# Attention score products over 128 rows, with one query stack per head

### What does this kernel compute?

```python
qkv = jnp.einsum('bysd,ed->byse', x, w_qkv) + b_qkv
qkv = qkv.reshape(B, S, NUM_HEADS, 3 * HEAD_DIM).transpose(0, 2, 1, 3)
q, k, v = jnp.split(qkv, 3, axis=-1)
logits = jnp.einsum('bhqd,bhkd->bhqk', q, k) / math.sqrt(HEAD_DIM)
attn = jax.nn.softmax(logits, axis=-1)
vals = jnp.einsum('bhqk,bhkd->bhqd', attn, v)
return jnp.einsum('bse,oe->bso', vals.transpose(0, 2, 1, 3).reshape(B, S, EMBED_DIM), w_out) + b_out
```

### Which lines change?

`qstack` gets two slots per pair, one for each head. A head's queries lie in its 64 rows of its own slot, and the other 64 rows stay zero. Both kinds of score products now contract over all 128 rows of the pair's key stack. The row of the maxima is moved by four DMAs of one row instead of two of two rows. The larger stack takes room, so two of the convolution's temporaries (`coarse`'s second half and `fine`) are placed in rooms that already exist.

```diff
--- before.py
+++ after.py
@@ -177,7 +177,7 @@
     EARLY = 10
     SIZES = (2, 0, 1)
 
-    def __init__(self, ctx, nc, taps, size_rooms, whole_rooms):
+    def __init__(self, ctx, nc, taps, coarse_room, size_rooms, whole_rooms):
         def sb(name, shape):
             return ctx.enter_context(nc.sbuf_tensor("k_" + name, shape, F32))
 
@@ -197,8 +197,8 @@
         self.q = sb("q", [P, self.GROUPS, 4, LA])
         self.pz, self.sines = sb("pz", [P, LB, self.HC]), sb("sines", [P, LB, self.HC])
 
-        coarse, fine = sb("coarse", [P, 2, LB, self.HC]), sb("fine", [P, LB, self.HC])
-        self.angles = [coarse[:, 0, :, :], coarse[:, 1, :, :], self.sines[:, :, :], self.pz[:, :, :]]
+        coarse, fine = sb("coarse", [P, LB, self.HC]), by_step(taps)
+        self.angles = [coarse[:, :, :], by_step(coarse_room), self.sines[:, :, :], self.pz[:, :, :]]
         self.sizes = [*(by_step(room) for room in size_rooms), fine[:, :, :]]
         whole = self.q[:, :, :, :].rearrange("p g j a -> p (g j a)").rearrange("p (k b c) -> p k b c", k=2, b=LB)
         self.whole = [by_step(whole_rooms[0]), whole[:, 0, :, :], whole[:, 1, :, :], by_step(whole_rooms[1])]
@@ -468,7 +468,7 @@
         qk_hi = sb("qk_hi", [P, TILES, S], F32R)
         qk_lo = sb("qk_lo", [P, TILES, S], F32R)
         vones = sb("vones", [P, NJ, NH, 2 * HD])
-        qstack = sb("qstack", [P, PAIRS, S], F32R)
+        qstack = sb("qstack", [P, 2 * PAIRS, S], F32R)
         kstack = sb("kstack", [P, PAIRS, S], F32R)
         maxima = sb("maxima", [P, NJ, NH])
         negmax = sb("negmax", [QUADS, 2, S], F32R)
@@ -505,7 +505,7 @@
             return min(UNITS, LAG + 2 * n + (BURST if n > SINES_BEFORE else 0))
 
         staged = nc.dram_tensor("staged", (2, 2, 3, P, S), F32).ap()
-        tables = TapTables(ctx, nc, late,
+        tables = TapTables(ctx, nc, late, projections.room[:, 4:6, :, :].rearrange("p a h e -> p (a h e)"),
                            [tile[:, :, :].rearrange("p m s -> p (m s)").bitcast(F32) for tile in (qk_hi, qk_lo)],
                            [ap.rearrange("p a s -> p (a s)") for ap in (probs[:, RING - 1, :, :], valsT[:, :, :])])
         bqk = tables.bias
@@ -518,7 +518,7 @@
             for h in range(2):
                 for k in places:
                     at = 64 * h + HD * k
-                    eng.dma_start(stack[at:at + HD, 0, :].bitcast(F32), tile[h:h + 8 * HD - 7:8, m, :].bitcast(F32))\
+                    eng.dma_start(stack[at:at + HD, h if stack is qstack else 0, :].bitcast(F32), tile[h:h + 8 * HD - 7:8, m, :].bitcast(F32))\
                        .then_inc(stacked[0], 16)
 
         def fetch(eng, half, first):
@@ -526,7 +526,10 @@
             for which, stack in enumerate((qstack, kstack)):
                 rows = staged[half, which].rearrange("s (e g h) t -> h (s e) g t", g=4, h=2)
                 for h in range(2):
-                    eng.dma_start(stack[64 * h:64 * h + ROWS, 4 * half + first:4 * half + 4, :].bitcast(F32),
+                    pairs = slice(4 * half + first, 4 * half + 4)
+                    if stack is qstack:
+                        pairs = slice(2 * pairs.start + h, 2 * pairs.stop, 2)
+                    eng.dma_start(stack[64 * h:64 * h + ROWS, pairs, :].bitcast(F32),
                                   rows[h, :, first:, :]).then_inc(stacked[half + 1], 16)
 
         def wait_values(eng, n):
@@ -571,7 +574,7 @@
                                         (qk_hi, 1, 0), (qk_lo, 1, 1), (qk_hi, 1, 2)):
                 sp.dma_start(staged[1, which, slot], part(source, 2 + which)).then_inc(staged_in[1], 16)
             sp.wait_ge(staged_in[1], 6 * 16)
-            sp.wait_ge(shifted[0], 2 * 16)
+            sp.wait_ge(shifted[0], 4 * 16)
             fetch(sp, 1, 0)
             sp.dma_start(wout[:, :, :], w["wout4"].rearrange("(g p) n -> p g n", p=P)).then_inc(late_in, 16)
             sp.dma_start(bo[:, :], w["bo"].partition_broadcast(P)).then_inc(late_in, 16)
@@ -620,13 +623,13 @@
             def shift_rows(g):
                 act.wait_ge(max_full, g + 1)
                 if g >= 2:
-                    act.wait_ge(shifted[g - 2], 2 * 16)
+                    act.wait_ge(shifted[g - 2], 4 * 16)
                 act.activation(negmax[:, g % 2, :], heads[0:4, g % 2, :], ACT.Copy, scale=-1.0).then_inc(max_done, 1)
                 act.wait_ge(max_done, g + 1)
-                for p in range(2):
-                    act.dma_start(qstack[ROWS:ROWS + 65:64, 2 * g + p, :].bitcast(F32),
-                                  negmax[2 * p:2 * p + 2, g % 2, :].bitcast(F32))\
-                       .then_inc(shifted[g], 16)
+                for head in range(4):
+                    row = ROWS + 64 * (head % 2)
+                    act.dma_start(qstack[row:row + 1, 4 * g + head, :].bitcast(F32),
+                                  negmax[head:head + 1, g % 2, :].bitcast(F32)).then_inc(shifted[g], 16)
 
             def exps(n, pair):
                 for i in (2 * pair, 2 * pair + 1):
@@ -746,9 +749,8 @@
                 if t == 0:
                     pe.wait_ge(stacked[(p > 0) + (p > 3)], (12 if p == 0 else 4) * 16)
                 for j in range(2):
-                    rows = slice(64 * j, 64 * (j + 1))
-                    mm = pe.matmul(unit_buffer(u)[:, j, :], qstack[rows, p, t * P:(t + 1) * P],
-                                   kstack[rows, p, :], start=True, stop=True)
+                    mm = pe.matmul(unit_buffer(u)[:, j, :], qstack[:, 2 * p + j, t * P:(t + 1) * P],
+                                   kstack[:, p, :], start=True, stop=True)
                 mm.then_inc(score_full, 1)
 
             def maxima_of(g):
@@ -764,9 +766,9 @@
             def scoresT_of(n, pair):
                 g, t = n // NJ, n % NJ
                 if t == 0 and pair == 0:
-                    pe.wait_ge(shifted[g], 2 * 16)
+                    pe.wait_ge(shifted[g], 4 * 16)
                 for i in (2 * pair, 2 * pair + 1):
-                    p, rows = 2 * g + i // 2, slice(64 * (i % 2), 64 * (i % 2 + 1))
+                    p = 2 * g + i // 2
                     at = 4 * n + i
                     if at < 2:
                         pe.wait_ge(lo_done, at + 1)
@@ -774,7 +776,7 @@
                         pe.wait_ge(score_free, LAG)
                     else:
                         pe.wait_ge(scoreT_free, at - 3)
-                    pe.matmul(scoresT[:, i, :], kstack[rows, p, t * P:(t + 1) * P], qstack[rows, p, :],
+                    pe.matmul(scoresT[:, i, :], kstack[:, p, t * P:(t + 1) * P], qstack[:, 4 * g + i, :],
                               start=True, stop=True).then_inc(scoreT_full, 1)
 
             def values(n, half):
```

### What does the profiler show before the change?

How to read it: one execution, slowest core, us unless ns; L and a number is a source line. 1 busy time by engine, 2 the same in 40 slices (tenths; PEclk the granted TensorE clock), 3 DMA queues, 4 the chain that set the end, 5 groups by cost and what they waited for, 6 DMA issues and landing times. The chain is left out here.

```text
span 541.1 us, 8571 instructions; the slowest of 8 cores (532.6 to 541.1 us)
## 1 busy us (share of the span) xinstructions
PE 451.8 (83%) x3330; PEld 333.2 (62%) x3330; DVE 337.5 (62%) x710; ACT 259.4 (48%) x441; POOL 141.3 (26%) x91
## 2 busy tenths in 40 slices
PE   7736486899298999987989988759899999999687
PEld 4412122248186767866869877647688888877442
DVE  5795658444577889867764444541975555768811
ACT  1624855765558785353323424325644444543042
POOL 3799899500216201010010101012111110202300
PEclk8955777889579999998999999988899999999979
DMA  5465600000420225321100002004227314000001
GB/s 133 152 197 106 216 2 1 2 1 0 165 52 2 63 58 167 121 80 35 51 1 2 1 1 107 2 1 161 85 81 221 116 50 96 5 0 1 1 0 39
DMA packets 28921, 34.84 MB, mean 64 GB/s; under 512 B 13591, under 2 KB 20674, under 8 KB 28882
## 3 DMA queue, kind: packets, MB, share of 16 engines
q1 hardware_dynamic: 28514, 33.72, 21.3%
q10 hardware_dynamic: 368, 0.59, 0.5%
HBM read 29.41 MB, written 4.46 MB: 63 GB/s over the span
## 5 line engine op out<-in xcount | busy, mean ns | idle before, releaser
L638 ACT ACTIVATE probs<-scoresT 128x512 f32<-128x512 f32 x64 | 33.7, 600 | 22.7 <-PE scoresT L777 21.3
L695 DVE TENSOR_REDUCE maxima<-scores 128x2 f32<-128x1024 f32 x27 | 32.9, 1219 | 17.9 <-PE scores L750 17.9
L2280 ACT ACTIVATE up<-m_ups,b 128x512 f32<-128x512 f32 (+1 forms) x27 | 18.5, 685 | 46.3 <-PE m_ups L2480 46.3
L1217 POOL TENSOR_TENSOR ro<-osum,minus_half 128x8 f32<-128x8 f32 x4 | 7.5, 1872 | 123.7 <-DVE osum L1667 123.7
L2387 DVE SCALAR_TENSOR_TENSOR pre<-m_ups,b,up 128x512 f32<-128x512 f32 (+1 forms) x27 | 20.1, 744 | 30.9 <-ACT up L2280 30.5
L750 PE MATMUL scores<-kstack,qstack 64*128 64x512 f32 x54 | 17.1, 628 | 17.4 <-DVE maxima L695 17.4
L1249 ACT ACTIVATE qkvg<-g_front 128x512 f32<-128x512 f32 x32 | 18.4, 593 | 22.4 <-PE g_front L1811 14.7
L2474 PE MATMUL m_ups<-m_XT_hi,vg_hi 128*128 128x512 f32 (+1 forms) x60 | 26.0, 434 | 3.5 <-DVE pre L2387 2.6
L787 PE MATMUL heads<-probs,vones 128*32 128x256 f32 x256 | 25.9, 466 | 0.0
L2474 PE MATMUL m_ups<-m_XT_hi,vg_lo 128*128 128x512 f32 (+1 forms) x60 | 25.3, 422 | 0.0
L683 DVE RECIPROCAL rall<-heads 128x128 f32<-128x128 f32 (+1 forms) x14 | 14.9, 1063 | 16.4 <-PE heads L787 16.4
(11 more groups left out here) (391 smaller groups left out, 1302.5 us busy)
## 6 DMA issues: line engine op xcount, KB each, us to landing
qkvg<-in_w SPq DMA_DIRECT2D x9, 704.0 KB, 4.3
late<-g_blocks SPq DMA_DIRECT2D x8, 512.0 KB
w<-in_w2a SPq DMA_DIRECT2D x9, 256.0 KB
staged<-qk_hi SPq DMA_DIRECT2D x8, 256.0 KB, 4.9
staged<-qk_lo SPq DMA_DIRECT2D x4, 256.0 KB, 5.2
room<-in_Wk SPq DMA_DIRECT2D x1, 1024.0 KB, 12.5
room<-in_Wq SPq DMA_DIRECT2D x1, 1024.0 KB, 14.2
room<-in_Wv SPq DMA_DIRECT2D x1, 1024.0 KB, 7.8
```

The costliest lines, as they stand in the source:

```text
L638: act.activation(probs[:, n % RING, i, :], scoresT[:, i, :], ACT.Exp, scale=0.25)\
L695: dve.tensor_reduce(maxima[:, t, 2 * p:2 * p + 2], unit_buffer(u), AXX, ALU.max).then_inc(score_free, 1)
L2280: act.activation(up[0:s, k, :], ups[0:s, k, 0, :], ACT.Identity, bias=b13[0:s, e, 0, m:m + 1])\
```

### How fast was the old version?

| | us |
|---|---|
| median of 3 runs | 545.54 (544.23 to 575.27) |
| profiled execution, its own time | 543.16 |
| its span, slowest core | 541.1 |
| TensorE busy in the span | 451.8 (83%) |
| VectorE busy | 337.5 (62%) |
| ScalarE busy | 259.4 (48%) |
| GpSimd busy | 141.3 (26%) |
| mean granted TensorE clock, by core | 0.893 to 0.904 |
| first and last start of L750 | 21.9 and 92.3 |
| first and last start of L777 | 45.0 and 120.2 |

### Faster or slower?

Slower: a run takes 2.3% more time than it did.

| | before | after |
|---|---|---|
| median of 4 runs, us | 545.39 (544.23 to 575.27) | 562.94 (556.58 to 594.26) |
| ratio of undisturbed runs | 1 | 1.0228 (95%: 1.0186 to 1.0271) |
| profiled execution, its own time | 543.16 | 556.58 |
| its span, slowest core | 541.1 | 554.5 |
| median span of the 8 cores | 538.7 | 549.2 |

Two of the four runs after and one of those before were disturbed (the cores of one die or of both ran at a lower clock and took longer), which draws the median after up; the ratio leaves them out, and 1.0228 times 545.4 is 557.8 us, so the change costs 12.4 us.

What follows compares the result with a forecast made beforehand. It took TensorE, with VectorE's maxima and a clock that at times halves, to bound the attention stage; terms of +5, +5, +8, +2, +2 and +1 us, less a warmer clock's return, were taken as +17: 562 us, range 551 to 574.

Steps and rivals of the forecast that it cites:

- products in sequence: Attention stage: with all 128 rows occupied, a pair's two score products must follow each other instead of running side by side.
- The pair of products over 128 rows: Score products of two heads: a pair grows from 0.49 to about 0.85 us at full clock, 0.79 to 1.6 at half.
- half-step: Attention stage with units: 12 at full clock gain some 0.65 us each where VectorE doesn't hide it, +5 us.
- Behind the last product for the maxima: Stage from 105 us on, no units left, clock nearly full: about 0.3 us more per pair, 16 pairs, +5 us.
- The slower start: First ten units of the attention stage, no longer shorter than a maximum (1.2 us): +2 us.
- A burst of more units in the second step: Attention stage: slower burst units, +2 us.
- what the clock gives back: Whole sum: about +16 to +23 us less what a warmer clock returns, taken as +17.
- ten half-steps at half clock: Attention stage: each gains 1.6 us; half of them counted because fuller TensorE time should raise the clock sooner, +8 us.
- The DMAs of the maxima: Moving the maxima's rows: twice as many shifts, +1 us.
- The clearing of the query stack: Query stack: the doubled clearing ends before VectorE is needed; no time added.
- The strongest way to the other side: Attention stage: full clock throughout, cold windows shrink 6 us, VectorE hides most unit products, 552 us; within 2% given 0.27.

### Why was the prediction right, and which of its terms were not?

The prediction said slower, 562 us with a range of 551 to 574. The measured ratio of 1.0228 makes 557.8 us, 12.4 us more than before, where it forecast 17. The direction held, and so did the mechanism that it gave most weight, products in sequence; two of its terms were far off, one each way. The main cause is that two things now run one after the other that ran side by side or in fewer steps. The two heads' products of a pair, once together in the two halves of the array, follow each other: 1.1 to 1.3 per cent, 6 to 7 us (551.38 us with them in sequence and the DMAs on two queues, 545.70 us with them side by side again, ratios 1.0127 and 1.0014). And four DMAs in place of two bring the maxima of each of the four groups of heads, all issued by ScalarE: 0.9 to 1.1 per cent, 5 to 6 us (ratio 1.0228 on one queue, 1.0127 on two; 1.0101 and 1.0014 with all products on 64 rows; 1.0216 and 1.0102 with the maxima's alone on 64). With the products on 64 rows and the four DMAs on two queues, 1.0014 is left.

Term by term:

- The pair of products over 128 rows was priced at about 0.85 us at full and 1.6 us at half clock. It measured 0.73 and 1.22. The step that failed: the 395 ns of a 128-row product was taken for the distance to the next one. It is the length of one instruction, and these overlap. The kernel before had shown it, where products over 128 rows follow each other (timeline, one start every 0.23 us):

```profile
409.74 0.39 PE L2474 MATMUL m_ups<-m_XT_hi,m_rest_hi 128*128 128x512 f32 x1
409.97 0.40 PE L2474 MATMUL m_ups<-m_XT_hi,m_rest_lo 128*128 128x512 f32 x1
```

  The second product of a pair thus adds 0.24 us at full clock and 0.43 at half, not 0.36 and 0.8. The Trainium skill, "TensorE: Matmul & The Clock Gate", section "Wait — 56ns, not 53.3ns?", puts the distance of back-to-back products of 512 columns at 215.7 ns warm and 426.7 ns cold; this trace agrees within 0.03 us.
- A half-step is one transposed pair, at most one pair for the maxima, and eight products with the values. With a pair for the maxima in it, it was to gain 0.65 us at full clock and 1.6 at half. Two starts of the transposed pair lay 1.82 us apart before and 2.05 after at full clock (+0.23), and 2.16 and 3.01 at half (+0.85, twice 0.43). At full clock TensorE had waited 0.32 us for VectorE in each such half-step and no longer did, so part of the longer products was hidden. Where VectorE's work lasts longest nothing changed (2.65 and 2.67 us), as forecast. Before, then after; the first two lines of each at half clock, the others at full:

```profile
51.41 0.79 PE L777 MATMUL scoresT<-qstack,kstack 64*128 64x512 f32 x2
...
53.57 0.75 PE L777 MATMUL scoresT<-qstack,kstack 64*128 64x512 f32 x2
...
76.59 0.50 PE L777 MATMUL scoresT<-qstack,kstack 64*128 64x512 f32 x2
...
77.41 0.50 PE L750 MATMUL scores<-kstack,qstack 64*128 64x512 f32 x2 [0.32 <-DVE maxima L695]
...
78.41 0.50 PE L777 MATMUL scoresT<-qstack,kstack 64*128 64x512 f32 x2
```

```profile
55.79 1.22 PE L779 MATMUL scoresT<-qstack,kstack 128*128 128x512 f32 x2
...
58.80 1.22 PE L779 MATMUL scoresT<-qstack,kstack 128*128 128x512 f32 x2
...
87.43 0.73 PE L779 MATMUL scoresT<-qstack,kstack 128*128 128x512 f32 x2
...
89.48 0.73 PE L779 MATMUL scoresT<-qstack,kstack 128*128 128x512 f32 x2
```

- Behind the last product for the maxima, 16 transposed pairs were to gain 0.3 us each, 5 us. (They start from 94.6 us on; only 9 of them start after 105 us, the point that the prediction named.) At full clock they started 0.99 and 1.22 us apart in turn before, and 1.23 apart after, so about 0.13 us is gained; at half clock it is 0.43 (1.73 and 2.16). Before, then after:

```profile
113.36 0.49 PE L777 MATMUL scoresT<-qstack,kstack 64*128 64x512 f32 x2
...
114.58 0.51 PE L777 MATMUL scoresT<-qstack,kstack 64*128 64x512 f32 x2
```

```profile
126.85 0.73 PE L779 MATMUL scoresT<-qstack,kstack 128*128 128x512 f32 x2
...
128.08 0.73 PE L779 MATMUL scoresT<-qstack,kstack 128*128 128x512 f32 x2
```

- The slower start, ten units (pairs for the maxima) long, was to cost 2 us. The stage did start 2.2 us later, but only 0.8 to 0.9 us of this is the products' (it starts at 45.4 us with them on 128 rows and the DMAs on two queues, at 44.6 with them on 64; at 46.7 and 45.8 on one queue); the rest goes with the DMAs. A burst of more units in the second step was to cost another 2 us: the transposed pairs on either side of it lay 13.24 us apart before and 15.60 after.
- The products were to cost some 16 to 22 us less what the clock gives back; they cost 6 to 7. The smaller distances and gains above account for part of the gap, and the warmer clock is the likely rest: the stage's time at half clock fell from 41 to 27 us, where ten half-steps at half clock had been halved by guess.
- The DMAs of the maxima were priced at 1 us and cost 5 to 6. This is the other step that failed: the prediction did not follow the four issues of 0.6 us each into the wait of the next product. In the last group that wait ended 3.59 us after the first issue instead of 2.14, and over the four groups this makes 5.3 us. ScalarE, which issues them, begins its next exponentials later as well (2.48 us after the first issue instead of 1.04). With two of the four on SyncE's queue the wait fell from 10.7 us to 6.4 us. The Trainium skill, "DMA: Bandwidth & Descriptors", section "Issuing engines are not separate DMA queues", says that starting DMAs from several engines saves only the time of starting them, usually small beside the DMA; the saving is real here, and with rows of 2 KB, whose wait is on the path, it was not small: 5 us of the program.
- The clearing of the query stack, doubled with it, was said to end before VectorE is needed. No cost is resolved: 1.0014 (0.9992 to 1.0035) with the other two undone.
- The strongest way to the other side, 552 us through a clock kept full for the whole stage, did not come: the clock rose to 0.845, not to 1.

So the total came close in part by luck: the term of the products was far too large and that of the DMAs far too small.

One thing the prediction did not see at all. On one queue, putting only one kind of product back on 64 rows gave nothing back (ratios 1.0283 with the transposed ones back, 1.0216 with the maxima's, against 1.0228). In the traces a pair of 64 rows beside a pair of 128 does not overlap with it: 1.88 us for the two at half clock, where two pairs of 64 take 1.15 and two of 128 take 2.01. With the transposed products back on 64 rows the clock of the stage was lower too, 0.77 against 0.845. How much of the time each of the two accounts for was not tried by itself.

### What carries over to other kernels?

Before filling a 128-row contraction with zeros, look whether the short products already overlap. Where two of them in opposite halves of the array start together, the pair of filled ones costs about one distance between starts more, and that distance is read from consecutive starts in the timeline, never from the mean of one. Ask also which engine set the pace there: what it hides is not paid. Count small DMAs on a waiting path by the queue that issues them; moving half to an idle queue took 5 us off this program. And when two neighbouring kinds of product can change shape, try them together and apart: here a mixture cost as much as both.

### What did the runs show of the hardware that was not expected?

The change between products over 64 rows and over 128 costs time of its own. A pair of each kind, one after the other, held TensorE for 1.88 us at half clock in either order, against 1.15 us for two pairs over 64 rows and 2.01 for two over 128; at full clock 1.09 against 0.66 and 1.11 us. So the first kind that is filled pays nearly the price of both.

The granted clock of the stage went with the shape of the products: on one queue 0.715 with both kinds on 64 rows (cores 0.66 to 0.73) and 0.845 with both on 128 (0.80 to 0.87), on two queues 0.72 and 0.86, with all else alike. TensorE was also busy for a little more of the stage, 68.2 of 88.0 us against 63.0 of 83.8 on one queue. What about the longer products does this was not tried.
